# The sum of the exponentials as 16 more rows of the value products

## The chip, the cores and the metric

The kernel runs on one core of a Trainium2 chip. The metric is the device time of one execution in microseconds (us), lower is better. A core has four engines that compute (TensorE or PE, VectorE or DVE, ScalarE or ACT, GpSimd or POOL) and SyncE (SP), which issues most transfers. Each engine works through its own queue in order, and they meet through semaphores: an instruction that has not got its semaphore holds everything behind it on its engine.

## What is computed

4,096 tokens of width 256 go through an attention over the 16 heads of each token (not over other tokens), a residual and a layer norm, then a mixture of eight experts, two for each token, again with a residual and a layer norm. The change lies in the attention:

```python
att = jnp.einsum('bthd,btgd->bthg', q, k) / jnp.sqrt(jnp.float32(Dh))
att = jax.nn.softmax(att, axis=-1)
out = jnp.einsum('bthg,btgd->bthd', att, v)
out = out.reshape(B, T, D)
return out @ Wout + bout
```

For a token h and g run over 16 heads and d over 16 elements: 256 scores, and 256 sums over g of 16 products each.

## The kernel before

The tokens are 32 tiles of 128, one token to a partition. A first stage, to about 430 us, does attention, first layer norm and routing; a second one runs 71 blocks of expert rows; a third gathers, projects and normalises. The change concerns the first stage only, which is a software pipeline written out by hand: `slots` counts slots, and in each slot every engine takes one step for its own tile. `tile_of(m, j, lag, ...)` gives the tile: in one slot GpSimd multiplies queries by keys for tile t (`sprod`, L827), TensorE adds these up to scores for tile t-1 (L485), VectorE does maxima and differences for tile t-1 (`smax`, L1021; `sdiff`, L1031) and the values for tile t-2, ScalarE the exponential of tile t-1 and the layer norm of tile t-4. Order within an engine is the order of the code.

VectorE's part for tile t2 = t-2 was: `zsum`, the sum of the exponentials over g, out of the PSUM bank `ps_p` (L983); `lraw`, eight gate logits of tile t-4, which the trace shows as ps_o<-ps_y,lx (L991); `vprod`, 4,096 products of exponentials and values (L998); the reciprocal `zinv` of zsum (L1010); smax and sdiff of the next tile; the value sum `osum` over g (L1053); and `onorm`, osum times zinv (L1078). Each of zsum, zinv, osum and onorm raises the semaphore `norm_step` by one.

lraw waits among others for the first step of the layer norm of its tile, the copy `res` that ScalarE makes out of `ps_y`:

```python
if live4:
    dve.wait_ge(y_ready, t4 + 1)
    dve.wait_ge(ln_step, LN * t4 + 1)
    dve.wait_ge(lx_copied, t4 + 1)
```

ScalarE's slot begins with that layer norm for tile t-4: res with a row sum (L647), `neg_mean` (L649), the squares (L651), `veps` (L655). Then come the gate exponential `gexp` in slots with routing (L660), copies out of PSUM (L668, L674), the exponential of tile t-1 (L682), copies of queries and of keys and values for the next tile (L689, L696), the normalised tile `x1` (L709, x in the trace), which waits for GpSimd's `rstd` (L837), and in every fourth slot a cast of 2,048 expert weights, `w_hi` (L715). Every fourth slot of VectorE (first in the eleventh) also routes four tiles: some 25 small instructions from L957 to L1072, among them gz (L974), which waits for gexp, `vsum_eps` (L1038), and `posi` (L1072), for which GpSimd's sends (L793) wait. GpSimd also forms the rest of the weights, `w_lo` (L841), in two slots of four.

Of the kernel before, what the change touches and what calls it, by code (L numbers as in the profile page):

```python
# [22 lines left out]
ALU = mybir.AluOpType  # L23
ACT = mybir.ActivationFunctionType
AX = mybir.AxisListType

P = 128
N, D = 4096, 256
# [44 lines left out]
def postln_kernel(nc, d, out):  # L73

    with ExitStack() as ctx:
# [6 lines left out]
        def sem(name):  # L82
            return ctx.enter_context(nc.semaphore(name))
# [31 lines left out]
        def sb1(name, shape, dt=F32):  # L115
            return stage1.enter_context(nc.sbuf_tensor(name, shape, dt))
# [10 lines left out]
        sdiff = sb1("sdiff", [P, 2, HG])  # L127
        zsum = sb1("zsum", [P, H])
        zinv = sb1("zinv", [P, H])
        vprod = sb1("vprod", [P, HG, H])  # L130
        onorm = sb1("onorm", [P, 2, D])
# [93 lines left out]
        osum = ps_o[:, 0:D]  # L225
        lraw = ps_o[:, D:D + U * E].rearrange("p (t e) -> p t e", e=E)
        lscaled = ps_o[:, 320:352].rearrange("p (t e) -> p t e", e=E)
        pos8 = ps_o[:, 352:384].rearrange("p (t e) -> p t e", e=E)
        wg_sum = ps_o[:, 384:392]
        topf = ps_o[:, 392:400].rearrange("p (t s) -> p t s", s=TOPK)  # L230
        posf = ps_o[:, 412:420].rearrange("p (t s) -> p t s", s=TOPK)
        gmax, gzinv, vinv = ps_o[:, 400:404], ps_o[:, 404:408], ps_o[:, 408:412]

# [20 lines left out]
        max_ready, diff_ready = sem("max_ready"), sem("diff_ready")  # L254
        exp_ready = sem("exp_ready")
        vprod_ready = sem("vprod_ready")
# [33 lines left out]

        NORM, LN = 4, 4
        GROUPS = [(t, GT) for t in range(0, T - GT, GT)] + [(T - GT, GT - 1), (T - 1, 1)]
# [332 lines left out]
        def _(act):  # L625
# [5 lines left out]
            def slot(m, j, steady):  # L631
# [45 lines left out]
                if live:  # L677
                    act.wait_ge(diff_ready, t + 1)
                    if past(1):
                        act.wait_ge(norm_step, NORM * (t - 1) + 1)  # L680
                        act.wait_ge(vprod_ready, t)
                    act.activation(ps_p[:, 0:HG], sdiff[:, jt % 2], ACT.Exp, scale=QUARTER).then_inc(exp_ready, 1)  # L682
# [16 lines left out]
                if live:  # L699
                    act.wait_ge(rstd_ready, t + 1)  # L700
                    if past(1):
                        act.wait_ge(x1_ready, t)
                    if past(U):
                        act.wait_ge(route_step, ROUTED[m * 2 + (j - 6) // GT - 1])
                    inverse = rstd[:, jt:jt + 1]
                    act.activation(mean_shift[:, jt:jt + 1], neg_mean[:, jt % 2:jt % 2 + 1], ACT.Copy, scale=inverse).then_inc(shift_step, 1)
                    act.wait_ge(shift_step, t + 1)

                    act.activation(x1[:, t, 0:D], res[:, jt % 2], ACT.Identity, bias=mean_shift[:, jt:jt + 1],  # L709
                                   scale=inverse).then_inc(x1_ready, 1)  # L710

                if j % GT == 2 and (steady or m * 2 + j // GT < NG):
# [195 lines left out]
        def _(dve):  # L908
# [23 lines left out]
            def slot(m, j, steady):  # L932
# [45 lines left out]

                if live2:
                    dve.wait_ge(exp_ready, t2 + 1)  # L980
                    if past2(1):
                        dve.wait_ge(norm_step, NORM * t2)
                    dve.tensor_reduce(zsum[:], ps_p[:, 0:HG].rearrange("p (h g) -> p h g", h=H), AX.X,  # L983
                                      ALU.add).then_inc(norm_step, 1)
                if live4:
# [6 lines left out]
                if routed:  # L992
                    dve.wait_ge(route_step, at + 7)
                    dve.tensor_tensor(score[:, 0:n], gexp[:, 0:n], gzinv[:, 0:n].rearrange("p (t o) -> p t o", o=1).broadcast_to([P, n, E]),
                                      ALU.mult).then_inc(route_step, 1)
                if live2:
                    dve.wait_ge(kv_copied, t2 + 1)
                    dve.tensor_tensor(  # L998
                        vprod[:].rearrange("p (h d) g -> p h d g", h=H),
                        ps_p[:, 0:HG].rearrange("p (h o g) -> p h o g", h=H, o=1).broadcast_to([P, H, DH, H]),  # L1000
                        kv[:, jt2 % GT, D:].rearrange("p (o d g) -> p o d g", o=1, g=H).broadcast_to([P, H, DH, H]),
                        ALU.mult).then_inc(vprod_ready, 1)
                if routed:
                    dve.wait_ge(route_step, at + 8)
                    after_waits(dve)
                    for i in range(n):
                        dve.max(top[:, i], score[:, i]).then_inc(route_step, 1)
                if live2:
                    dve.wait_ge(norm_step, NORM * t2 + 1)
                    dve.reciprocal(zinv[:], zsum[:]).then_inc(norm_step, 1)  # L1010
                if routed:
# [15 lines left out]
                if live1:  # L1027
                    dve.wait_ge(max_ready, t1 + 1)
                    if past1(2):
                        dve.wait_ge(exp_ready, t1 - 1)  # L1030
                    dve.tensor_tensor(sdiff[:, b1].rearrange("p (h g) -> p h g", h=H),  # L1031
# [19 lines left out]
                if live2:  # L1051
                    dve.wait_ge(vprod_ready, t2 + 1)
                    dve.tensor_reduce(osum, vprod[:], AX.X, ALU.add).then_inc(norm_step, 1)  # L1053

# [19 lines left out]
                if live2:  # L1074
                    dve.wait_ge(norm_step, NORM * t2 + 3)
                    if past2(2):
# [165 lines left out]
```

## Time and profile before

| | before |
|---|---|
| time, median of 3 runs (lowest to highest) | 735.62 us (734.55 to 735.69) |
| profiled execution: time, span | 735.14 us, 733.3 us |
| first stage, VectorE's products and sums | 35 to 410 us |
| busy over the span | PE 87%, DVE 81%, POOL 72%, ACT 40% |
| value sum L1053, 32 times | 141.3 us, 4.416 each |
| value products L998, 32 times | 141.2 us, 4.413 each |
| score products L827, 32 times | 229.3 us, 7.167 each |

Times in the timeline are microseconds from the start of the span: the start of an instruction, its duration, its engine and line, what it writes and reads, and in brackets how long the engine stood idle before it and what released it. Small instructions overlap their neighbours, so what one costs is read from start to start. Busy shares are an average over stages with different limits.

### The profile page before, as it was taken

The numbers are of one execution on the slowest core, as the hardware profiler recorded it, in microseconds if no ns is written. First come the engines' busy times: TensorE is split into PE (matmuls) and PEld (weight loads), VectorE is DVE, ScalarE is ACT, GpSimd is POOL, SyncE is SP. The second block draws the span as 40 slices with busy tenths as digits, with TensorE's granted clock in tenths as the row PEclk, the third lists the DMA queues.
The fourth block names the chain that finished last, engine by engine and source line by source line (L and its number), as shares of the span: only waits on it lengthen the run. The fifth ranks groups of instructions, "written<-read, shape, count | busy, mean of one in ns | idle before, by whom it ended". The sixth has DMA issues, their size and how long they took to land.

```text
span 733.3 us, 12569 instructions
## 1 busy us (share of the span) xinstructions
PE 636.2 (87%) x3418; PEld 455.6 (62%) x3441; DVE 594.1 (81%) x994; ACT 295.6 (40%) x747; POOL 530.1 (72%) x461
## 2 busy tenths in 40 slices
PE   5899999989998998998976307999999999939894
PEld 3688888878786877786855103444544444518784
DVE  1299999999999999999999534887878887835994
ACT  2224434434343433434323213555555555512564
POOL 3888959898989898989994443666666666637772
PEclk9999999999999999999997657999999999977998
DMA  6311201302212113131101832444444444449962
GB/s 208 80 57 30 82 25 32 116 30 72 73 58 96 49 41 105 39 105 38 36 22 47 306 116 61 150 138 141 137 150 136 146 131 148 135 161 384 360 230 87
DMA packets 48306, 83.57 MB, mean 114 GB/s; under 512 B 6606, under 2 KB 30926, under 8 KB 47215
## 3 DMA queue, kind: packets, MB, share of 16 engines
q1 hardware_dynamic: 33038, 45.71, 20.2%
q0 software_dynamic: 8816, 27.21, 10.3%
q10 hardware_dynamic: 6384, 9.84, 3.8%
q8 instruction: 31, 0.51, 0.3%
q14 instruction: 37, 0.30, 0.1%
HBM read 49.50 MB, written 33.24 MB: 113 GB/s over the span
## 4 chain that ended last, share of the span: by engine, by line
PE 33%; issue 23%; DVE 19%; POOL 18%; DMA 3%; ACT 1%; POOLq 0%; SPq 0%; DVEq 0%; ACTq 0%
DVE ps_o L1053 11%; POOL sprod L827 9%; PE ps_kv L586 4%; PE ps_q L586 4%; PE ps_s L586 4%; PE ps_t L586 4%; PE ps_p L586 4%; PE ps_y L586 4%; PE ps_s L485 3%; POOL w_raw L897 3%; POOL w_lo L841 2%; PE ps_o L570 2%; POOL routed_x L793 2%; DMA routed_x<-x,posi 1%; DMA sprod<-routed_g 1%
## 5 line engine op out<-in xcount | busy, mean ns | idle before, releaser
L485 PE MATMUL ps_s<-sprod,eye 128*128 128x256 f32 x1024 | 233.2, 387 | 18.3 <-POOL sprod L827 16.1
L827 POOL TENSOR_TENSOR sprod<-qt,kv 128x4096 f32<-128x4096 f32 x32 | 229.3, 7167 | 23.1 <-ACT kv L696 19.7
L485 PEld LDWEIGHTS ps_s<-sprod,eye 128*128 128x128 f32 x1024 | 195.7, 193 | 52.1 <-POOL sprod L827 19.7
L1053 DVE TENSOR_REDUCE ps_o<-vprod 128x256 f32<-128x4096 f32 x32 | 141.3, 4416 | 0.0
L998 DVE TENSOR_TENSOR vprod<-ps_p,kv 128x4096 f32<-128x4096 f32 x32 | 141.2, 4413 | 0.0
L875 POOL TENSOR_TENSOR w_raw<-kv,w_raw 128x256 bf16<-128x256 f32 x71 | 46.0, 648 | 72.6 <-ACT w_raw L737 72.5
L793 POOL DMA_INDIRECT routed_x<-x,posi x64 | 64.1, 1002 | 39.9 <-POOL x L805 21.9
L885 POOL DMA_INDIRECT routed_g<-vprod,row_id x71 | 71.3, 1004 | 15.7 <-issue 10.8
L731 ACT COPY xtok<-ps_o 128x512 bf16<-128x512 bf16 x71 | 41.6, 586 | 82.2 <-PE ps_o L570 82.2
L668 ACT COPY ot<-ps_t 128x256 f32<-128x256 f32 x32 | 11.9, 372 | 148.2 <-PE ps_t L504 113.2
L897 POOL TENSOR_TENSOR w_raw<-sprod 128x512 f32<-128x512 f32 x32 | 39.9, 1270 | 7.9 <-DMA sprod<-routed_g 6.7
L570 PEld LDWEIGHTS ps_o<-eye_b,w_raw 128*128 128x128 bf16 x284 | 21.8, 99 | 30.9 <-issue 13.3
L570 PE MATMUL ps_o<-eye_b,w_raw 128*128 128x128 bf16 x284 | 27.9, 221 | 12.9 <-POOL w_raw L875 11.7
L531 PE MATMUL ps_y<-wout,ot 128*128 128x264 f32 x128 | 36.1, 405 | 1.8 <-ACT ot L668 1.8
L531 PEld LDWEIGHTS ps_y<-wout,ot 128*128 128x128 f32 x128 | 24.8, 197 | 19.1 <-issue 13.5
L841 POOL TENSOR_TENSOR w_lo<-w_raw,w_hi 128x512 bf16<-128x512 f32 x32 | 36.3, 1150 | 0.0
L513 PE MATMUL ps_q<-wq,xt 128*128 128x264 f32 x128 | 35.0, 397 | 0.0
L737 ACT CAST w_raw<-kv 128x256 bf16<-128x256 f32 x71 | 28.9, 407 | 14.0 <-DMA kv<-routed_x 14.0
L1021 DVE TENSOR_REDUCE smax<-ps_s 128x16 f32<-128x256 f32 x32 | 11.9, 373 | 27.0 <-PE ps_s L485 27.0
L519 PE MATMUL ps_kv<-wup,lat 65*128 65x512 f32 x64 | 33.7, 607 | 0.0
L682 ACT ACTIVATE ps_p<-sdiff 128x256 f32<-128x256 f32 x32 | 12.4, 387 | 49.9 <-DVE sdiff L1031 49.5
L1131 DVE TENSOR_TENSOR ps_kv<-ps_kv,sprod 128x512 f32<-128x512 f32 x24 | 16.7, 696 | 15.8 <-PE ps_kv L586 15.6
(202 smaller groups left out, 1221.2 us busy)
## 6 DMA issues: line engine op xcount, KB each, us to landing
sprod<-routed_g SPq DMA_DIRECT2D x32, 512.0 KB, 7.4
kv<-routed_x SPq DMA_DIRECT2D x71, 129.0 KB, 2.3
w_raw<-in_w_dram SPq DMA_DIRECT2D x8, 1024.0 KB, 5.2
xtok<-in_x_dram SPq DMA_DIRECT2D x32, 128.0 KB, 2.1
sprod<-in_b_dram ACTq DMA_DIRECT2D x8, 512.0 KB, 9.3
out_dram<-vprod ACTq DMA_DIRECT2D x8, 512.0 KB, 4.1
xt<-in_xT_dram SPq DMA_DIRECT2D x31, 128.0 KB, 2.2
routed_x<-pad SPq DMA_DIRECT2D x11, 129.0 KB, 3.7
```

Source lines behind the costliest of these rows:

```text
L485: mm = pe.matmul(ps_s[:, 0:HG], eye[:], sprod[:, b, k], start=(k == 0), stop=(k == DH - 1))
L531: pe.matmul(ps_y[:, 0:D + E], ot[:, c], wout[:, c], start=(c == 0), stop=False)
L570: tr = pe.transpose(ps_xt[:, at:at + P], xsplit[:, jb, s, c * P:(c + 1) * P], eye_b[:])
L586: mm = pe.matmul(hidden_bank[jb][half][:], xts[:, jb, x, kc], w[:, bass.ds(e, 1), at:at + HID].rearrange("p o n -> p (o n)"), start=(n == ...
L793: pool.indirect_dma_start(routed_x, bass.IndirectOffsetOnAxis(ap=posi[:, q % 2, n, s:s + 1], axis=0), x1[:, t], None).then_inc(sent[s][n], 16)
L827: pool.tensor_tensor(sprod[:, b].rearrange("p d (h g) -> p d h g", h=H), qr, kr, ALU.mult).then_inc(sprod_ready, 1)
L841: pool.tensor_tensor(w1_lo[:, bass.ds(g, 1), c * 512:(c + 1) * 512].rearrange("p o n -> p (o n)"), w1_raw[:, c * 512:(c + 1) * 512], w1_hi ...
L875: pool.tensor_tensor(xsplit[:, jb, 1], xrow[:, b % 6, 0:D], xsplit[:, jb, 0], ALU.subtract).then_inc(x_lo_done, 1)
L885: pool.indirect_dma_start(routed_g, bass.IndirectOffsetOnAxis(ap=row_id[:, b % 6:b % 6 + 1], axis=0), grow[:, b % 4], None).then_inc(g_out ...
L897: pool.tensor_tensor(mixed_g[:, t % 4], yg[:, jt, 0], yg[:, jt, 1], ALU.add).then_inc(mixed, 1)
L998: dve.tensor_tensor(vprod[:].rearrange("p (h d) g -> p h d g", h=H), ps_p[:, 0:HG].rearrange("p (h o g) -> p h o g", h=H, o=1).broadcast_t ...
L1053: dve.tensor_reduce(osum, vprod[:], AX.X, ALU.add).then_inc(norm_step, 1)
```

## The change

zsum and its instruction go. Instead `vprod` gets 16 more rows of 16 per token, 272 in place of 256, and the exponentials themselves stand in them, so that the value sum gives zsum as its last 16 outputs, in the PSUM bank `ps_o`. ScalarE writes them: after x1, ahead of the cast, it computes the exponential of tile t-1 a second time out of sdiff, into vprod. This write waits until the value sum of the tile before has read vprod; the value sum waits for it by a new semaphore, `weights_copied`; and sdiff's buffer is free when the second exponential has read it. The reciprocal moves behind the value sum. vprod now waits itself for the first exponential and for the sum before it. `norm_step` counts three steps for a tile. The other parts of ps_o move up by 16 elements.

```diff
-        vprod = sb1("vprod", [P, HG, H])
+        vprod = sb1("vprod", [P, HG + H, H])
...
+        zsum = ps_o[:, D:D + H]
...
-        NORM, LN = 4, 4
+        NORM, LN = 3, 4
...
                     if past(1):
-                        act.wait_ge(norm_step, NORM * (t - 1) + 1)
                         act.wait_ge(vprod_ready, t)
...
+                t, jt, live, past = tile_of(m, j, 1, steady)
+                if live:
+                    if past(1):
+                        act.wait_ge(norm_step, NORM * (t - 1) + 1)
+                    act.activation(vprod[:, HG:HG + H].rearrange("p h g -> p (h g)"), sdiff[:, jt % 2], ACT.Exp, scale=QUARTER).then_inc(weights_copied, 1)
...
-                if live2:
-                    dve.wait_ge(exp_ready, t2 + 1)
-                    if past2(1):
-                        dve.wait_ge(norm_step, NORM * t2)
-                    dve.tensor_reduce(zsum[:], ps_p[:, 0:HG].rearrange("p (h g) -> p h g", h=H), AX.X,
-                                      ALU.add).then_inc(norm_step, 1)
...
                 if live2:
+                    dve.wait_ge(exp_ready, t2 + 1)
+                    if past2(1):
+                        dve.wait_ge(norm_step, NORM * t2 - 2)
                     dve.wait_ge(kv_copied, t2 + 1)
...
-                if live2:
-                    dve.wait_ge(norm_step, NORM * t2 + 1)
-                    dve.reciprocal(zinv[:], zsum[:]).then_inc(norm_step, 1)
...
                     if past1(2):
-                        dve.wait_ge(exp_ready, t1 - 1)
+                        dve.wait_ge(weights_copied, t1 - 1)
...
                     dve.wait_ge(vprod_ready, t2 + 1)
-                    dve.tensor_reduce(osum, vprod[:], AX.X, ALU.add).then_inc(norm_step, 1)
+                    dve.wait_ge(weights_copied, t2 + 1)
+                    if past2(1):
+                        dve.wait_ge(norm_step, NORM * t2)
+                    dve.tensor_reduce(ps_o[:, 0:D + H], vprod[:], AX.X, ALU.add).then_inc(norm_step, 1)
+                    dve.wait_ge(norm_step, NORM * t2 + 1)
+                    dve.reciprocal(zinv[:], zsum).then_inc(norm_step, 1)
```

VectorE before, from the value sum of one tile through an ordinary slot (no routing) to the last step ahead of the next sum; the names in brackets are the semaphores waited for:

```order
L1053 TENSOR_REDUCE ps_o<-vprod 128x256 [waits vprod_ready]
L1078 TENSOR_TENSOR onorm<-ps_o,zinv 128x256 [waits ot_ready,norm_step]
L983 TENSOR_REDUCE zsum<-ps_p 128x16 [waits norm_step,exp_ready]
L991 TENSOR_TENSOR ps_o<-ps_y,lx 128x8 [waits lx_copied,ln_step,y_ready]
L998 TENSOR_TENSOR vprod<-ps_p,kv 128x4096 [waits kv_copied]
L1010 RECIPROCAL zinv<-zsum 128x16 [waits norm_step]
L1021 TENSOR_REDUCE smax<-ps_s 128x16 [waits diff_ready,scores_ready]
L1031 TENSOR_TENSOR sdiff<-ps_s,smax 128x256 [waits exp_ready,max_ready]
```

VectorE in the changed kernel, the same stretch (its lines are numbered anew, the value sum is L1055):

```order
L1055 TENSOR_REDUCE ps_o<-vprod 128x272 [waits norm_step,weights_copied,vprod_ready]
L1057 RECIPROCAL zinv<-ps_o 128x16 [waits norm_step]
L1082 TENSOR_TENSOR onorm<-ps_o,zinv 128x256 [waits ot_ready,norm_step]
L990 TENSOR_TENSOR ps_o<-ps_y,lx 128x8 [waits lx_copied,ln_step,y_ready]
L1000 TENSOR_TENSOR vprod<-ps_p,kv 128x4096 [waits kv_copied,norm_step,exp_ready]
L1020 TENSOR_REDUCE smax<-ps_s 128x16 [waits diff_ready,scores_ready]
L1030 TENSOR_TENSOR sdiff<-ps_s,smax 128x256 [waits weights_copied,max_ready]
```

zsum is gone, the reciprocal stands between the value sum and onorm, and lraw, with its wait for ln_step, is the first instruction behind onorm.

ScalarE before, from the end of one slot with the cast into the layer norm of the next slot:

```order
L709 ACTIVATE x<-res,mean_shift,rstd 128x256 [waits shift_step]
L715 CAST w_hi<-w_raw 128x2048 [waits w1_in]
L647 ACTIVATE res,xsum<-ps_y 128x256 [waits x1_ready,ln_step,y_ready]
L649 ACTIVATE neg_mean<-xsum 128x1 [waits ln_step]
L651 ACTIVATE junk,sqsum<-res,neg_mean 128x256 [waits ln_step]
L655 ACTIVATE veps<-sqsum,eps 128x1 [waits rstd_ready,ln_step]
```

ScalarE in the changed kernel, the same stretch:

```order
L708 ACTIVATE x<-res,mean_shift,rstd 128x256 [waits shift_step]
L715 ACTIVATE vprod<-sdiff 128x256 [waits norm_step]
L720 CAST w_hi<-w_raw 128x2048 [waits w1_in]
L647 ACTIVATE res,xsum<-ps_y 128x256 [waits x1_ready,ln_step,y_ready]
L649 ACTIVATE neg_mean<-xsum 128x1 [waits ln_step]
L651 ACTIVATE junk,sqsum<-res,neg_mean 128x256 [waits ln_step]
L655 ACTIVATE veps<-sqsum,eps 128x1 [waits rstd_ready,ln_step]
```

The second exponential (vprod<-sdiff) stands between x1 and the cast, with a wait for norm_step, and the cast and res stand behind it. In slots without a cast, res follows it directly.

## Rows read from the trace of the kernel before

**Rows 1.** By stretch: busy PE, PEld, DVE, ACT, POOL (count), clock, DMA share, GB/s.

```profile
121.00:202.00 81.00, 78.45 (x388) 64.20 (x387) 79.10 (x123) 31.52 (x103) 74.05 (x39) 0.98 0.22 71
202.00:383.00 181.00, 165.58 (x816) 134.21 (x812) 173.70 (x235) 69.07 (x213) 165.31 (x90) 1.00 0.18 60
```

**Rows 2.** Groups of GpSimd, 131 to 383 us: busy us, mean ns, idle before.

```profile
L827 POOL TENSOR_TENSOR sprod<-qt,kv 128x4096 f32<-128x4096 f32 x21 | 150.5, 7168 | 0.6
L793 POOL DMA_INDIRECT routed_x<-x,posi x42 | 42.5, 1011 | 21.4 <-POOL x L805 13.4 <-issue 3.8 <-DVE gdiff L969 2.5
```

**Rows 3.** Timeline (start us, us, engine, line, operation) of GpSimd: its last such wait.

```profile
121.50 7.16 POOL L827 TENSOR_TENSOR sprod<-qt,kv 128x4096 f32<-128x4096 f32 x1 [1.01 <-ACT qt L689]
```

**Rows 4.** Timeline of VectorE, an ordinary slot.

```profile
217.91 0.42 DVE L1078 TENSOR_TENSOR onorm<-ps_o,zinv 128x256 f32<-128x256 f32 x1
218.44 0.42 DVE L983 TENSOR_REDUCE zsum<-ps_p 128x16 f32<-128x256 f32 x1
218.78 0.16 DVE L991 TENSOR_TENSOR ps_o<-ps_y,lx 128x8 f32<-128x8 f32 x1
218.85 4.41 DVE L998 TENSOR_TENSOR vprod<-ps_p,kv 128x4096 f32<-128x4096 f32 x1
223.18 0.24 DVE L1010 RECIPROCAL zinv<-zsum 128x16 f32<-128x16 f32 x1
223.34 0.36 DVE L1021 TENSOR_REDUCE smax<-ps_s 128x16 f32<-128x256 f32 x1
...
224.08 4.42 DVE L1053 TENSOR_REDUCE ps_o<-vprod 128x256 f32<-128x4096 f32 x1
228.53 0.42 DVE L1078 TENSOR_TENSOR onorm<-ps_o,zinv 128x256 f32<-128x256 f32 x1
```

**Rows 5.** Timeline of ScalarE, the exponential.

```profile
213.58 0.39 ACT L682 ACTIVATE ps_p<-sdiff 128x256 f32<-128x256 f32 x1 [2.98 <-DVE sdiff L1031]
```

**Rows 6.** Timeline of ScalarE, a slot with the weight cast.

```profile
156.37 1.88 ACT L715 CAST w_hi<-w_raw 128x2048 bf16<-128x2048 f32 x1
158.15 0.38 ACT L647 ACTIVATE res<-ps_y 128x256 f32<-128x256 f32 x1
...
158.65 0.20 ACT L649 ACTIVATE neg_mean<-xsum 128x1 f32<-128x1 f32 x1
...
159.52 0.29 ACT L655 ACTIVATE veps<-sqsum,eps 128x1 f32<-128x1 f32 x1
```

**Rows 7.** Timeline of VectorE, an early slot with routing, and the next vprod.

```profile
141.24 4.42 DVE L1053 TENSOR_REDUCE ps_o<-vprod 128x256 f32<-128x4096 f32 x1
...
147.28 0.19 DVE L974 TENSOR_REDUCE gz<-gexp 128x4 f32<-128x32 f32 x1 [0.30 <-ACT gexp L660]
...
148.09 4.42 DVE L998 TENSOR_TENSOR vprod<-ps_p,kv 128x4096 f32<-128x4096 f32 x1
...
155.09 4.42 DVE L1053 TENSOR_REDUCE ps_o<-vprod 128x256 f32<-128x4096 f32 x1
...
161.24 4.41 DVE L998 TENSOR_TENSOR vprod<-ps_p,kv 128x4096 f32<-128x4096 f32 x1
```

**Rows 8.** Timeline of VectorE, a late slot with routing, and the next vprod.

```profile
240.03 0.20 DVE L957 TENSOR_TENSOR ps_o<-ps_o,rstd 128x32 f32<-128x32 f32 x1 [0.46 <-ACT x L709]
...
241.70 0.18 DVE L974 TENSOR_REDUCE gz<-gexp 128x4 f32<-128x32 f32 x1 [0.71 <-ACT gexp L660]
...
248.70 0.82 DVE L1038 TENSOR_SCALAR vsum_eps<-vsum 128x4 f32<-128x4 f32 x1
...
250.17 4.42 DVE L1053 TENSOR_REDUCE ps_o<-vprod 128x256 f32<-128x4096 f32 x1
...
256.60 4.41 DVE L998 TENSOR_TENSOR vprod<-ps_p,kv 128x4096 f32<-128x4096 f32 x1
```

**Rows 9.** Timeline of GpSimd beside it.

```profile
242.32 7.16 POOL L827 TENSOR_TENSOR sprod<-qt,kv 128x4096 f32<-128x4096 f32 x1
```

**Rows 10.** Timeline of GpSimd, the last routed tiles.

```profile
400.94 0.96 POOL L793 DMA_INDIRECT routed_x<-x,posi  x1 [1.63 <-DVE posi L1072]
```

More of the change, by code:

```diff
@@ L127, in postln_kernel @@
         sdiff = sb1("sdiff", [P, 2, HG])
-        zsum = sb1("zsum", [P, H])
         zinv = sb1("zinv", [P, H])
-        vprod = sb1("vprod", [P, HG, H])
+        vprod = sb1("vprod", [P, HG + H, H])
         onorm = sb1("onorm", [P, 2, D])
@@ L225, in postln_kernel @@
         osum = ps_o[:, 0:D]
[L226 to L232, printed above, removed]
+        zsum = ps_o[:, D:D + H]
+        lraw = ps_o[:, D + H:D + H + U * E].rearrange("p (t e) -> p t e", e=E)
+        lscaled = ps_o[:, 336:368].rearrange("p (t e) -> p t e", e=E)
+        pos8 = ps_o[:, 368:400].rearrange("p (t e) -> p t e", e=E)
+        wg_sum = ps_o[:, 400:408]
+        topf = ps_o[:, 408:416].rearrange("p (t s) -> p t s", s=TOPK)
+        posf = ps_o[:, 428:436].rearrange("p (t s) -> p t s", s=TOPK)
+        gmax, gzinv, vinv = ps_o[:, 416:420], ps_o[:, 420:424], ps_o[:, 424:428]
         wout_t = vprod_all[:, 0:NC * D].rearrange("p (c n) -> p c n", c=NC)
@@ L254, in postln_kernel @@
         max_ready, diff_ready = sem("max_ready"), sem("diff_ready")
-        exp_ready = sem("exp_ready")
+        exp_ready, weights_copied = sem("exp_ready"), sem("weights_copied")
         vprod_ready = sem("vprod_ready")
@@ L996, in slot @@
                 if live2:
+                    dve.wait_ge(exp_ready, t2 + 1)
+                    if past2(1):
+                        dve.wait_ge(norm_step, NORM * t2 - 2)
                     dve.wait_ge(kv_copied, t2 + 1)
                     dve.tensor_tensor(
-                        vprod[:].rearrange("p (h d) g -> p h d g", h=H),
+                        vprod[:, 0:HG].rearrange("p (h d) g -> p h d g", h=H),
                         ps_p[:, 0:HG].rearrange("p (h o g) -> p h o g", h=H, o=1).broadcast_to([P, H, DH, H]),
@@ L1074, in slot @@
                 if live2:
-                    dve.wait_ge(norm_step, NORM * t2 + 3)
+                    dve.wait_ge(norm_step, NORM * t2 + 2)
                     if past2(2):
```

## The prediction, before the changed kernel was run

> **What bounds the kernel now.** I read the busy time by stretch first, then the idle time of each engine's groups, then single slots of the timeline. One slot is one pass of the first stage's loop, in which every engine works on its own tile of the pipeline. The change lies in this stage alone, and the reader is to see there that two engines are full at once. From 121 to 202 us VectorE is busy 79.1 of 81 us; from 202 to 383 it is busy 173.7 and GpSimd 165.3 of 181 [rows 1]. GpSimd's share understates it: from 131 to 383 us its score products stood idle for 0.6 us in all, and its indirect DMAs for 21.4 us in 42, mostly the gap behind its own small copy [rows 2]. Its last real wait for another engine ends at 121.50, for a ScalarE copy [rows 3]. From there GpSimd's chain is packed, and what VectorE gains does not move it. VectorE in turn is packed: an ordinary slot lasts 10.62 us from one onorm to the next (217.91 to 228.53), and nothing in it is an idle wait for another engine [rows 4]. Only the late slots with routing wait, 0.46 us for ScalarE's x1 and 0.71 us for the gate exponential, where the early ones wait 0.30 [rows 7, 8]. So GpSimd sets the late part, with VectorE close behind, and a VectorE slot that gets much longer takes over.
>
> **VectorE's own work.** Below, R is the end of the value sum. Removed: the zsum, which costs 0.34 us from start to start, and the reciprocal's old place, 0.16 [rows 4]. Also gone is the zsum's wait for onorm: onorm to lraw was 0.87 us and should be about 0.34, what 256 elements need start to start when nothing waits (as zsum to lraw) [rows 4]. Added: 256 elements in the value sum. From 0.42 us for 256 elements and 4.42 for 4,096 the slope is 1.04 ns an element, so 0.27 us, and the sum lasts 4.69. The reciprocal now stands between the sum and onorm and waits for the sum: 0.24 for itself and 0.03 for each release (the sum ends at 228.50, onorm starts at 228.53) [rows 4]. By itself VectorE would go from R to the next vprod in 0.03 + 0.24 + 0.03 + 0.34 + 0.07 = 0.71 us instead of 0.97 (217.91 less 0.03, to 218.85), then 5.07 us to the sum (5.23 less 0.16), then 4.69: 10.47 us per ordinary slot, 0.15 less than before.
>
> **The new chain through ScalarE.** This is the term that decides. The second exponential overwrites rows that the previous sum reads, so it waits for R; it stands at the end of ScalarE's slot, and behind it on ScalarE's queue come the weight cast in every fourth slot and then the first step of the next layer norm, the copy res. VectorE's lraw of the next slot waits for that first step, and vprod is queued behind lraw. A loop closes: sum, second exponential, (cast), res, lraw, vprod, sum. Before, res ran long ahead of lraw.
>
> Its length: release 0.03; the exponential 0.39, of which the next instruction overlaps 0.10 (the cast ends at 158.25 and res starts at 158.15) [rows 5, 6]. Then res, whose step is visible 0.50 later (158.15 to 158.65) [rows 6], 0.03 to lraw and 0.07 to vprod. In an ordinary slot vprod starts at R + 0.92: later than VectorE's own 0.71. The slot becomes 0.92 + 5.07 + 4.69 = 10.68, that is +0.06 instead of -0.15. With the cast, 1.78 us more from cast to res (156.37 to 158.15) [rows 6], vprod starts at R + 2.70 and the slot lasts 12.46. Seven casts bear on this. The first falls before any routing: 12.46 against 10.62, +1.84. The others follow a routed slot, whose tail already parted R and vprod: 1.73 us (159.51 to 161.24) in two early ones, so 11.38 before and +1.08 each [rows 7]; 2.01 us (254.59 to 256.60) in four later ones, 11.66 before and +0.80 each [rows 8].
>
> A slot with routing also meets ScalarE: res at R + 0.32, 1.37 us to veps, some 0.2 to the gate exponential behind it and 0.26 to VectorE's gz, an estimate from the same rows: gz at R + 2.15 [rows 6]. From gz to vprod took 0.81 us and loses about 0.27 with the zsum; vprod to the sum took 7.00 and loses 0.12 of the reciprocal's 0.23, since the index search waits for the maxima anyway [rows 7]. The slot becomes 2.69 + 6.88 + 4.69 = 14.26. The early ones lasted 13.85 (141.24 to 155.09) [rows 7], so +0.41 in two. The late ones were longer by what they waited: 0.46 for x1, 0.41 more for gz, and 0.66 because vsum_eps lasted 0.82 and ended (249.52) as GpSimd's score product ended (249.48) [rows 8, 9]; they took about 15.4. If VectorE runs later than GpSimd these three waits go: -1.1 each, in three slots; two more, at 202 and 395 us, carry part of them, and I take -0.2 each. This is the weakest term: if vsum_eps still meets a score product, 0.66 each comes back, 2 us.
>
> The Trainium skill (SBUF — State Buffer, Who interferes with whom) says that VectorE's one-input scalar operations in a two-port mode and GpSimd exclude each other for a whole instruction. The 0.82 us of vsum_eps agrees with it; it would leave the 2 us in place if the phases of the two engines stayed as they are.
>
> **The sum.** Over the 30 slots from the first sum to the last routed one: start +0.1 (a longer sum, less a slot without logits); 15 ordinary x 0.06 = +0.9; first cast +1.84; two early casts +2.16; four late casts +3.2; two early routed +0.82; two partial -0.4; three late routed -3.3; and +0.27 for the reciprocal ahead of the last routing. In all +5.6 us. Of this some 3.4 us arise before 121 us, on the way to the copies for which GpSimd then waits [rows 3], and shift its whole packed chain; the rest VectorE collects later, when it is the later of the two. The end of the stage follows VectorE already: the last sends wait 1.63 us for its posi [rows 10], so the shift reaches the end. The stage behind is untouched. The bounds: 3.4 us if GpSimd alone carries the shift, some 8 if vsum_eps stays blocked.
>
> The profiled execution lasted 735.14 us with a span of 733.3, and 735.14 + 5.6 = 740.7. That run lies 0.48 below the median of the three shown, 735.62; against the median the sum gives 741.2, which I predict.
>
> **The rivals.** First, the loop through ScalarE has slack and nothing gets slower. It decides on one point: whether the step of res is there by R + 0.61 in ordinary slots, and by R + 1.7 behind the cast, where VectorE needs about that long to the next lraw. Then VectorE's gains and the longer routed slots cancel, GpSimd sets the time and only the reciprocal ahead of the last routing (0.27) and the second exponential before the last gate exponential (0.3) remain: +0.6, 736.2. For it: ScalarE is busy 31.5 of 81 us [rows 1]. Against: its busy share does not count, the order on its queue does, and a cast alone is 1.88 us [rows 6].
>
> Second, the second exponential costs more than the first, because it writes SBUF, or its release takes longer. Bounds: 0.3 from its start to the next instruction's, as here, and 0.5, if it had to be finished and seen like res before neg_mean [rows 6]. At +0.2 in each of 29 slots the loop grows by 5.8: 747. Against it, the first exponential has the same shape and input [rows 5].
>
> Third, faster: VectorE is the pace all along and the moved reciprocal costs no more than before. Then each slot gains 0.53 for zsum and its wait, gives 0.27 for the sum, and 30 slots give 30 x -0.26 = -7.8: 727.8. Rows 2 speak against it, since GpSimd's packed chain leaves no room for it, and so does the loop.
>
> [...]
>
> **How the numbers follow.** A measurement of this kernel can tell 0.2%, 1.5 us, from no change. Forecast (the loop paces VectorE, 738.5 to 744): 0.75. First rival, 736: 0.10. Second, 747, and what else lengthens the loop: 0.12. Third, faster: 0.03. The range 738.0 to 746.0 leaves out the first and third rivals and half of the second's tail. Faster 0.03, same 0.10, slower 0.87.
>
> **What would show it.** In the profile after: lraw waits idle for ScalarE's res, about 0.2 us in ordinary slots and near 1 to 2 us in slots behind the cast; vprod starts at R + 0.9 and R + 2.7; the sum lasts 4.69; the second exponential starts 0.03 behind R; the waits for x1 in routed slots are gone; GpSimd's sprod near 121.5 starts some 3.4 us later and then stays packed. I am wrong if lraw does not wait, if GpSimd's products wait for ScalarE again late in the stage, or if the late routed slots keep their 15.4 us.

## The result and the profile after

The changed kernel takes 747.93 us (median of 4 runs, 746.96 to 750.28) against 735.62 us for the kernel before (734.55 to 735.69). The ratio is 1.0176, with a 95% interval of 1.0149 to 1.0202: slower by 12.3 us. The forecast was slower by 5.6 us, with a range that ended at 746.0. The profiled execution of the changed kernel is its longest, 750.28 us with a span of 748.5; it stands 15.14 us above the profiled one of before (735.14). All times of the traces below are compared between these two executions.

By stretch (columns as in [rows 1]), the changed kernel:

```profile
121.00:202.00 81.00, 78.08 (x370) 64.09 (x369) 76.94 (x93) 33.84 (x108) 72.12 (x40) 0.96 0.23 71
202.00:383.00 181.00, 168.14 (x825) 136.63 (x824) 171.00 (x240) 73.33 (x224) 163.67 (x91) 0.98 0.18 59
```

VectorE falls from 79.10 to 76.94 and from 173.70 to 171.00 us, and GpSimd loses about 2 us in each stretch: both now wait. ScalarE is still busy for only 0.4 of the time, and it is the engine they wait for. The view by stretch doesn't tell that; the timelines do.

VectorE (start us, us, engine, line, operation, idle before and who ended it): a slot with the weight cast, an ordinary slot, a late slot with routing, and the sum of the last slot that routes four tiles, with its posi. They answer to [rows 4, 7, 8]:

```profile
160.31 4.68 DVE L1055 TENSOR_REDUCE ps_o<-vprod 128x272 f32<-128x4352 f32 x1
...
167.69 0.17 DVE L990 TENSOR_TENSOR ps_o<-ps_y,lx 128x8 f32<-128x8 f32 x1 [1.20 <-ACT res L647]
167.83 4.42 DVE L1000 TENSOR_TENSOR vprod<-ps_p,kv 128x4096 f32<-128x4096 f32 x1
...
221.73 4.68 DVE L1055 TENSOR_REDUCE ps_o<-vprod 128x272 f32<-128x4352 f32 x1
226.45 0.26 DVE L1057 RECIPROCAL zinv<-ps_o 128x16 f32<-128x16 f32 x1
226.74 0.42 DVE L1082 TENSOR_TENSOR onorm<-ps_o,zinv 128x256 f32<-128x256 f32 x1
227.31 0.17 DVE L990 TENSOR_TENSOR ps_o<-ps_y,lx 128x8 f32<-128x8 f32 x1 [0.15 <-ACT res L647]
227.45 4.42 DVE L1000 TENSOR_TENSOR vprod<-ps_p,kv 128x4096 f32<-128x4096 f32 x1
231.79 0.41 DVE L1020 TENSOR_REDUCE smax<-ps_s 128x16 f32<-128x256 f32 x1
...
232.58 4.68 DVE L1055 TENSOR_REDUCE ps_o<-vprod 128x272 f32<-128x4352 f32 x1
...
250.27 0.19 DVE L979 TENSOR_REDUCE gz<-gexp 128x4 f32<-128x32 f32 x1 [0.54 <-ACT gexp L660]
...
257.04 0.16 DVE L1037 TENSOR_SCALAR vsum_eps<-vsum 128x4 f32<-128x4 f32 x1
...
404.48 4.68 DVE L1055 TENSOR_REDUCE ps_o<-vprod 128x272 f32<-128x4352 f32 x1
...
410.42 0.17 DVE L1076 CAST posi<-ps_o 128x8 uint32<-128x8 f32 x1 [0.28 <-DVE ps_o L1069]
```

With R for the end of the value sum: in the ordinary slot R is 226.41, lraw stands idle for res until 227.31, and vprod starts at R + 1.04. The slot lasts 10.85 us (221.73 to 232.58). Behind the cast R is 164.99, lraw waits 1.20 us, and vprod starts at R + 2.84. In the late routed slot x1 is no longer waited for, and vsum_eps lasts 0.16 us instead of 0.82.

ScalarE beside it, and the end of the stage. The first five rows answer to [rows 5, 6]:

```profile
165.03 0.42 ACT L715 ACTIVATE vprod<-sdiff 128x256 f32<-128x256 f32 x1 [3.35 <-DVE ps_o L1055]
165.35 1.88 ACT L720 CAST w_hi<-w_raw 128x2048 bf16<-128x2048 f32 x1
167.14 0.38 ACT L647 ACTIVATE res<-ps_y 128x256 f32<-128x256 f32 x1
...
226.45 0.42 ACT L715 ACTIVATE vprod<-sdiff 128x256 f32<-128x256 f32 x1 [2.53 <-DVE ps_o L1055]
226.77 0.36 ACT L647 ACTIVATE res<-ps_y 128x256 f32<-128x256 f32 x1
...
409.20 0.42 ACT L715 ACTIVATE vprod<-sdiff 128x256 f32<-128x256 f32 x1 [4.18 <-DVE ps_o L1055]
409.53 0.37 ACT L647 ACTIVATE res<-ps_y 128x256 f32<-128x256 f32 x1
...
410.88 0.29 ACT L655 ACTIVATE veps<-sqsum,eps 128x1 f32<-128x1 f32 x1
```

The second exponential starts 0.04 us behind R each time, having waited 2.5 to 4.2 us for it, and res stands right behind it or behind the cast. That is the loop: sum, exponential, (cast), res, lraw, vprod, sum.

GpSimd's groups from 131 to 383 us (columns as in [rows 2]), the two that are shown there:

```profile
L832 POOL TENSOR_TENSOR sprod<-qt,kv 128x4096 f32<-128x4096 f32 x21 | 150.5, 7169 | 2.2 <-ACT qt L688 1.5 <-issue 0.2
L798 POOL DMA_INDIRECT routed_x<-x,posi x42 | 42.5, 1011 | 21.4 <-POOL x L810 16.8 <-issue 3.7 <-ACT x L708 0.8
```

And its timeline, where the first row answers to [rows 3], the second to [rows 9] and the one at 414.15 to [rows 10]:

```profile
125.69 7.16 POOL L832 TENSOR_TENSOR sprod<-qt,kv 128x4096 f32<-128x4096 f32 x1 [1.51 <-ACT qt L688]
...
247.92 7.17 POOL L832 TENSOR_TENSOR sprod<-qt,kv 128x4096 f32<-128x4096 f32 x1
...
411.26 0.57 POOL L842 TENSOR_TENSOR rstd<-veps,mhalf 128x1 f32<-128x1 f32 x1 [10.85 <-ACT veps L655]
...
414.15 0.96 POOL L798 DMA_INDIRECT routed_x<-x,posi  x1 [0.30 <-issue]
...
422.18 0.18 POOL L810 COPY x<-second 128x2 f32<-128x2 f32 x1 [3.28 <-DMA routed_x<-x,posi]
...
430.23 0.57 POOL L842 TENSOR_TENSOR rstd<-veps,mhalf 128x1 f32<-128x1 f32 x1
```

From 125.69 on its score products are packed again (the 1.5 us idle in the group is the wait ahead of that very product), 4.19 us later than before. The end of the stage is where it looks different. The same piece of GpSimd's timeline in the kernel before, around the send that [rows 10] show:

```profile
396.74 0.57 POOL L837 TENSOR_TENSOR rstd<-veps,mhalf 128x1 f32<-128x1 f32 x1 [5.56 <-ACT veps L655]
...
409.29 0.19 POOL L805 COPY x<-second 128x2 f32<-128x2 f32 x1 [1.57 <-DMA routed_x<-x,posi]
...
415.33 0.57 POOL L837 TENSOR_TENSOR rstd<-veps,mhalf 128x1 f32<-128x1 f32 x1
```

Before, that send waited 1.63 us for posi. After, posi is there at 410.59 (410.42 + 0.17) and the send starts at 414.15: it no longer waits for posi, but for the rstd ahead of it on GpSimd's queue, which starts at 411.26 and had itself waited 10.85 us for ScalarE's veps. Between the two stand a copy and the last send of the tiles before.

**Where the 15.14 us lie.** The sum of the last slot that routes four tiles, its posi and the res of tile 29, in the kernel before, from the timelines of VectorE and ScalarE:

```profile
394.55 4.42 DVE L1053 TENSOR_REDUCE ps_o<-vprod 128x256 f32<-128x4096 f32 x1
...
399.93 0.17 DVE L1072 CAST posi<-ps_o 128x8 uint32<-128x8 f32 x1 [0.28 <-DVE ps_o L1065]
```

```profile
395.00 0.36 ACT L647 ACTIVATE res<-ps_y 128x256 f32<-128x256 f32 x1
```

This sum, called the last routed one here, ends at 409.16 (404.48 + 4.68) instead of 398.97 (394.55 + 4.42): the loop has collected 10.19 us. The last rstd but one starts at 430.23 instead of 415.33, which is 14.90: 4.71 more in the tail of the stage. What lies behind it, the expert stage above all, adds the last 0.24.

### The profile page after: what moved, and what is told of

The parts are those of the page before. It is cut to its first block, busy times and chain, and to the rows that moved or that the text cites. A ratio compares the mean times of both kernels' runs of the same rounds, so it can differ in the third digit from the quotient of the medians.

```text
span 748.5 us, 12601 instructions
## 1 busy us (share of the span) xinstructions
PE 637.7 (85%) x3418; PEld 458.0 (61%) x3441; DVE 596.9 (80%) x962; ACT 306.4 (41%) x779; POOL 530.4 (71%) x461
## 4 chain that ended last, share of the span: by engine, by line
PE 37%; issue 25%; POOL 19%; DVE 9%; DMA 5%; ACT 3%; POOLq 1%; SPq 0%; DVEq 0%; ACTq 0%
PE ps_s L485 18%; POOL sprod L832 6%; POOL routed_g L890 5%; DVE ps_o L1055 5%; POOL w_raw L902 3%; POOL routed_x L798 2%; PE ps_q L513 2%; PE ps_s L586 2%; PE ps_t L586 2%; PE ps_q L586 2%; PE ps_kv L519 2%; PE ps_p L586 2%; PE ps_y L586 2%; PE ps_kv L586 2%; DMA routed_x<-x,posi 1%
## 5 line engine op out<-in xcount | busy, mean ns | idle before, releaser
L485 PE MATMUL ps_s<-sprod,eye 128*128 128x256 f32 x1024 | 237.9, 392 | 9.8 <-POOL sprod L832 6.5
L485 PEld LDWEIGHTS ps_s<-sprod,eye 128*128 128x128 f32 x1024 | 199.3, 197 | 43.7 <-POOL sprod L832 8.1
L1055 DVE TENSOR_REDUCE ps_o<-vprod 128x272 f32<-128x4352 f32 x32 | 149.9, 4683 | 0.0
L715 ACT ACTIVATE vprod<-sdiff 128x256 f32<-128x256 f32 x32 | 13.3, 417 | 86.0 <-DVE ps_o L1055 86.0
L543 PE MATMUL ps_r<-member,before_b 128*128 128x8 bf16 x32 | 3.4, 172 | 34.5 <-DVE member L1043 34.5
```

What stands on the lines that cost most here:

```text
L485: mm = pe.matmul(ps_s[:, 0:HG], eye[:], sprod[:, b, k], start=(k == 0), stop=(k == DH - 1))
L1055: dve.tensor_reduce(ps_o[:, 0:D + H], vprod[:], AX.X, ALU.add).then_inc(norm_step, 1)
```

## The experiments

The theory is the loop: the second exponential waits for the previous sum on ScalarE's queue, and res and lraw are queued behind it. A second part of it is the tail: the exponential of the last tile (31) holds the layer norm of tile 29 and with it GpSimd's last sends. The rivals are that the second exponential itself, the longer value sum or the reciprocal's new place costs the time. In the table, the first column of times is the shift of R in the last routed slot against before, the second how much more the last rstd but one was shifted, both from the timelines of the profiled executions. The first column includes what an execution was off by already at its first value sum: -0.49 to +0.45 us, and +1.39 in cast_first. What lies behind that rstd is in neither column; it was between 2.17 us shorter and 0.32 longer than in the profiled execution of before.

| run | loop, us | tail, us | median, us | ratio to before (95%) |
|---|---|---|---|---|
| the changed kernel | +10.19 | +4.71 | 747.93 | 1.0176 (1.0149 to 1.0202) |
| exp_behind_norm | +0.08 | +0.28 | 734.47 | 1.0003 (0.9986 to 1.0021) |
| cast_first | +3.54 | +4.58 | 741.58 | 1.0090 (1.0059 to 1.0121) |
| lraw_behind_vprod | +1.46 | +5.01 | 739.44 | 1.0066 (1.0048 to 1.0083) |
| last_exp_behind_norm | +10.75 | +0.73 | 744.06 | 1.0123 (1.0090 to 1.0155) |
| exp_alone_waits | +4.73 | +5.47 | 743.86 | 1.0136 (1.0107 to 1.0165) |
| exp_alone_free | +0.20 | -0.92 | 733.85 | 1.0011 (0.9992 to 1.0029) |
| reciprocal_moved | +1.31 | +0.30 | 736.07 | 1.0027 (1.0010 to 1.0044) |
| two_row_sets | +0.46 | +0.12 | 735.14 | 1.0014 (0.9998 to 1.0030) |

The first four experiments ran beside runs of the kernel before with a median of 734.27, the last four with 734.06; the ratios are taken against these.

### exp_behind_norm: the second exponential later on ScalarE's queue

The changed kernel, with the second exponential behind the layer norm and the gate exponential of the next slot, so that it holds nothing up.

```diff
                     act.activation(gexp[:, 0:size], gdiff[:, 0:size], ACT.Exp).then_inc(gexp_ready, 1)
+                t, jt, live, past = tile_of(m, j, 2, steady)
+                if live:
+                    if past(1):
+                        act.wait_ge(norm_step, NORM * (t - 1) + 1)
+                    act.activation(vprod[:, HG:HG + H].rearrange("p h g -> p (h g)"), sdiff[:, jt % 2], ACT.Exp, scale=QUARTER).then_inc(weights_copied, 1)
...
-                t, jt, live, past = tile_of(m, j, 1, steady)
-                if live:
...
-                    act.activation(vprod[:, HG:HG + H].rearrange("p h g -> p (h g)"), sdiff[:, jt % 2], ACT.Exp, scale=QUARTER).then_inc(weights_copied, 1)
```

> The changed kernel with one move: the second exponential stands behind the layer norm and the gate exponential of the next slot instead of ahead of the cast and of res. Loop theory (sum, second exponential, cast, res, lraw, vprod): lraw no longer waits, vprod starts about 0.8 us after the sum in ordinary slots (1.04 in the changed kernel) and the casts cost nothing; also the late wait of GpSimd's rstd before the last sends goes. Time 735 to 737. Rival (VectorE's own longer work, the sum over 272 rows and the reciprocal behind it, made the time): little changes, 745 or more.

It gives 734.47 us, a little below the 735 to 737 that were expected: the whole loss is gone, with the longer sum, the second exponential and the moved reciprocal all still there. On VectorE, an ordinary slot and the routing step behind the next ones:

```profile
217.72 0.26 DVE L1057 RECIPROCAL zinv<-ps_o 128x16 f32<-128x16 f32 x1
...
218.36 0.16 DVE L990 TENSOR_TENSOR ps_o<-ps_y,lx 128x8 f32<-128x8 f32 x1
218.43 4.41 DVE L1000 TENSOR_TENSOR vprod<-ps_p,kv 128x4096 f32<-128x4096 f32 x1
...
248.12 1.05 DVE L1037 TENSOR_SCALAR vsum_eps<-vsum 128x4 f32<-128x4 f32 x1
```

From R (217.69) to vprod is 0.74 us, where the prediction had 0.71 for VectorE by itself, and lraw waits for nothing. The ordinary slot is 10.55 us, 0.07 shorter than before. That is not gained. GpSimd's score products stand idle for 0.6 us in 21, just as in [rows 2], and VectorE gives its time back in the routed slots. The early ones last 14.18 and 14.20 us instead of 13.85, since the longer sum and the reciprocal ahead of the routing add more than the missing zsum saves: a routed slot and the three behind it take 46.6 us together, against 46.5 before. In the late ones (15.73 instead of 15.48) vsum_eps lasts 1.05 us and ends (249.17) as GpSimd's product ends (249.12).

### cast_first: the weight cast ahead of the second exponential

```diff
+                if j % GT == 2 and (steady or m * 2 + j // GT < NG):
...
+                    act.copy(w1_hi[:, g], w1_raw[:]).then_inc(w1_hi_done, 1)
                 t, jt, live, past = tile_of(m, j, 1, steady)
...
-                if j % GT == 2 and (steady or m * 2 + j // GT < NG):
...
-                    act.copy(w1_hi[:, g], w1_raw[:]).then_inc(w1_hi_done, 1)
```

> The changed kernel with the weight cast ahead of the second exponential. Loop theory: the 1.8 us of the cast leave the loop in seven slots, vprod follows the sum by some 1.9 us in them instead of 2.84 (the first by 1.04); ordinary slots keep 10.85 us, and the late wait of the last sends stays: 740 to 742. Rival (the instruction itself and its write to SBUF cost the time, wherever it stands): no change, 747 to 748.

741.58 us, in the middle of what the loop theory expected. ScalarE in the slot of the cast:

```profile
159.90 1.88 ACT L714 CAST w_hi<-w_raw 128x2048 bf16<-128x2048 f32 x1
163.35 0.42 ACT L720 ACTIVATE vprod<-sdiff 128x256 f32<-128x256 f32 x1 [1.57 <-DVE ps_o L1055]
163.68 0.37 ACT L647 ACTIVATE res<-ps_y 128x256 f32<-128x256 f32 x1
```

The cast now lies in the time in which the exponential waits anyway. The slots behind it shrink from 12.65 to 11.29 and 11.56 us, and the ordinary ones stay at 10.85. The tail is as long as in the changed kernel. The first value sum of this execution ended 1.39 us later than before already (47.58 against 46.19): its first scores came 1.13 us later from TensorE, ahead of any second exponential, and the rest is the longer sum. From there the loop collects 2.15 us (3.54 - 1.39), where the changed kernel collects 10.24 from its own first sum. So some 8 us of the loop hang on the cast being queued behind a waiting instruction.

### lraw_behind_vprod: VectorE no longer queues vprod behind lraw

```diff
-                if live4:
...
-                    dve.tensor_tensor(lraw[:, jt4], ps_y[:, D:D + E], lx[:, jt4], ALU.add).then_inc(lraw_ready, 1)
...
                         ALU.mult).then_inc(vprod_ready, 1)
+                if live4:
...
+                    dve.tensor_tensor(lraw[:, jt4], ps_y[:, D:D + E], lx[:, jt4], ALU.add).then_inc(lraw_ready, 1)
```

> The changed kernel with lraw behind vprod on VectorE, ScalarE's order untouched. Loop theory: VectorE is freed, slots back to about 10.6 us, while the wait of GpSimd's rstd before the last sends (some 4.7 us) stays: 740 to 742. Rival (what counts is that ScalarE is late with its copies for GpSimd and TensorE, not lraw): no change, 746 to 748.

739.44 us, a little below what was expected of it. The loop is cut on its other side: from R to vprod takes 0.67 us, the ordinary slot 10.55, and R is only 1.46 us late at the last routed slot. What remains is the tail, 5.01 us, and GpSimd shows it:

```profile
402.52 0.57 POOL L842 TENSOR_TENSOR rstd<-veps,mhalf 128x1 f32<-128x1 f32 x1 [10.60 <-ACT veps L655]
```

The wait for veps is as long as in the changed kernel (10.85), though the loop is gone: the two losses are separate.

### last_exp_behind_norm: only the last tile's second exponential moved

```diff
+                if m * U + j == T + 3:
+                    act.wait_ge(norm_step, NORM * (T - 2) + 1)
+                    act.activation(vprod[:, HG:HG + H].rearrange("p h g -> p (h g)"), sdiff[:, (T - 1) % 2], ACT.Exp, scale=QUARTER).then_inc(weights_copied, 1)
...
-                if live:
+                if live and t < T - 1:
                     if past(1):
```

> The changed kernel; only the second exponential of the last tile (tile 31) stands behind the layer norm of the next slot. If the stage's last 4.7 us come from that one wait (res of tile 29 behind it, so rstd, so GpSimd's sends), 743 to 744.5. If they come from elsewhere (transfers, the clock): 747 to 748.

744.06 us, as expected: 3.9 less than the changed kernel for one instruction moved in one slot of 32. ScalarE and then GpSimd at the end of the stage:

```profile
405.47 0.36 ACT L647 ACTIVATE res<-ps_y 128x256 f32<-128x256 f32 x1
...
409.75 0.42 ACT L664 ACTIVATE vprod<-sdiff 128x256 f32<-128x256 f32 x1 [2.63 <-DVE ps_o L1059]
```

```profile
407.20 0.57 POOL L846 TENSOR_TENSOR rstd<-veps,mhalf 128x1 f32<-128x1 f32 x1 [6.25 <-ACT veps L655]
...
411.97 0.96 POOL L802 DMA_INDIRECT routed_x<-x,posi  x1 [2.19 <-DVE posi L1080]
```

The layer norm of tile 29 runs 4 us ahead of the sum, and the sends wait for posi again. The tail is down from 4.71 to 0.73 us and the loop is as it was. So the tail is shown to come from that one exponential.

### exp_alone_waits and exp_alone_free: the second exponential alone, with and without its wait

The kernel before, which keeps its zsum and its value sum of 256 rows, with a second exponential added at the place that the change gives it. It writes 16 rows that nobody reads. In exp_alone_waits it waits for the previous value sum; exp_alone_free leaves out that line, the wait for norm_step, and has the rest.

```diff
+                t, jt, live, past = tile_of(m, j, 1, steady)
+                if live:
+                    if past(1):
+                        act.wait_ge(norm_step, NORM * (t - 1) + 3)
+                        act.wait_ge(weights_copied, t)
+                    act.activation(vprod[:, HG:HG + H].rearrange("p h g -> p (h g)"), sdiff[:, jt % 2], ACT.Exp, scale=QUARTER).then_inc(weights_copied, 1)
```

> The kernel before, with the second exponential alone: same place on ScalarE, same wait for the value sum, written into 16 more rows of vprod that nobody reads (so it is extra work, and the sum stays at 256 rows, with zsum and the reciprocal where they were). Loop theory: the casts stand in the loop (+1.9, 2 x 1.1, 4 x 0.8 us), ordinary slots gain under 0.1 each because zsum fills most of the wait, late routed slots shrink by 1 each, the last sends wait 4.7: 8 to 11 us over before. Rival (VectorE's own part of the change made the time): within 1 us of before.

> As exp_alone_waits, but the second exponential does not wait for the value sum (nobody reads its rows), so that only the instruction itself is added, 32 times 0.42 us of ScalarE. Loop theory: the wait is the cost, not the instruction: within 1.5 us of before. Rival (ScalarE's work or its writes to SBUF cost it): like exp_alone_waits.

With the wait the kernel takes 743.86 us, 9.8 above the runs of before beside it, as expected; without it 733.85, the same as before. ScalarE with the wait, and then without it:

```profile
223.71 0.42 ACT L717 ACTIVATE vprod<-sdiff 128x256 f32<-128x256 f32 x1 [2.27 <-DVE ps_o L1060]
224.03 0.37 ACT L647 ACTIVATE res<-ps_y 128x256 f32<-128x256 f32 x1
```

```profile
215.46 0.40 ACT L716 ACTIVATE vprod<-sdiff 128x256 f32<-128x256 f32 x1
215.76 0.36 ACT L647 ACTIVATE res<-ps_y 128x256 f32<-128x256 f32 x1
```

The instruction costs ScalarE 0.30 to 0.32 us until the next one starts, and nobody notices it. The wait makes all the difference between these two runs: behind the cast vprod starts at R + 2.78 here too, though the value sum is as short and the reciprocal where it was before. The ordinary slot stays at 10.63 us, since the zsum still keeps VectorE until R + 0.98. The wait alone is thus 9.8 us, less than the 12.3 of the whole change. In the changed kernel the slots are 0.22 us longer than here, ordinary ones (10.85 against 10.63) and those behind the cast (12.65 against 12.43), above all by the longer sum (4.68 instead of 4.42), which stands in the loop too; with the loop open, as in exp_behind_norm, the same sum costs nothing.

### reciprocal_moved: the reciprocal behind the value sum alone

```diff
-                if live2:
-                    dve.wait_ge(norm_step, NORM * t2 + 1)
-                    dve.reciprocal(zinv[:], zsum[:]).then_inc(norm_step, 1)
...
                     dve.tensor_reduce(osum, vprod[:], AX.X, ALU.add).then_inc(norm_step, 1)
+                    dve.wait_ge(norm_step, NORM * t2 + 2)
+                    dve.reciprocal(zinv[:], zsum[:]).then_inc(norm_step, 1)
```

> The kernel before with the reciprocal behind the value sum and nothing else. It shows what VectorE's side of the change costs where it is visible: onorm 0.3 us after the sum instead of 0.03, 0.16 saved in the old place, 0.13 more per ordinary slot. GpSimd sets the stage from 121 us on, so most is hidden: 0 to 1.5 us over before. If VectorE set the stage alone it would be 32 x 0.13 = 4 us.

736.07 us, 2.0 above before, where at most 1.5 was expected. VectorE at the new place:

```profile
220.24 0.25 DVE L1052 RECIPROCAL zinv<-zsum 128x16 f32<-128x16 f32 x1
220.53 0.42 DVE L1077 TENSOR_TENSOR onorm<-ps_o,zinv 128x256 f32<-128x256 f32 x1
...
225.80 0.41 DVE L1018 TENSOR_REDUCE smax<-ps_s 128x16 f32<-128x256 f32 x1
```

At the new place it costs 0.29 us (onorm starts at 220.53 instead of right behind the sum), and at the old one it saves 0.11, since smax, now right behind vprod, lasts 0.41 instead of 0.36. The slot is 10.80, 0.18 longer than before.

### two_row_sets: the wait stays, but for the sum two tiles back

The changed kernel with two sets of 16 rows, one on each side of the 256. Even tiles sum rows 0 to 271, odd ones 16 to 287, and the second exponential needs the sum of two tiles back. In the code b2 is 0 for even tiles and 1 for odd ones.

```diff
-        vprod = sb1("vprod", [P, HG + H, H])
+        vprod = sb1("vprod", [P, HG + 2 * H, H])
...
-                    if past(1):
-                        act.wait_ge(norm_step, NORM * (t - 1) + 1)
+                    if past(2):
+                        act.wait_ge(norm_step, NORM * (t - 2) + 1)
+                    rows = (HG + H) * (jt % 2)
...
-                    dve.tensor_reduce(ps_o[:, 0:D + H], vprod[:], AX.X, ALU.add).then_inc(norm_step, 1)
+                    dve.tensor_reduce(ps_o[:, H * b2:H * b2 + D + H], vprod[:, H * b2:H * b2 + HG + H], AX.X, ALU.add).then_inc(norm_step, 1)
...
```

> The changed kernel with two sets of 16 rows for the exponentials, one on each side of the products; even tiles sum rows 0 to 271, odd tiles 16 to 287. The second exponential then waits for the sum two tiles back, which has long ended, at its old place ahead of cast and res. Loop theory: no loop, slots of about 10.5 us, time as before or up to 1 us below: 733.5 to 735.5 where before is 734.3. Rival (the place of the instruction on ScalarE's queue costs, wait or not): 738 or more.

735.14 us, as expected and equal to before within the interval. On ScalarE nothing waits at the old place in the queue any more:

```profile
226.48 0.40 ACT L716 ACTIVATE vprod<-sdiff 128x256 f32<-128x256 f32 x1
226.79 0.36 ACT L647 ACTIVATE res<-ps_y 128x256 f32<-128x256 f32 x1
```

It removes both losses at once, as exp_behind_norm does. No run beats the kernel before: with the loop open, VectorE's ordinary slot is 0.07 us shorter, its routed slots are longer, GpSimd's products are packed (0.6 us idle here too), and the time is the same.

## Why the prediction was right and wrong

**Right: the direction and the mechanism.** The loop through ScalarE was called the term that decides, and exp_alone_waits, exp_alone_free and two_row_sets show it by itself: the wait is the cost, the instruction is not. Its signs are there as they were named: lraw waits 0.15 us in ordinary slots and 1.20 behind the cast, the sum lasts 4.68 (4.69 predicted), x1 is no longer waited for, and gz comes at R + 2.16 (2.15 predicted). GpSimd is packed from 125.69, 4.2 us later, where 3.4 were forecast.

**Right: vsum_eps.** It was called the weakest term, and the three late routed slots went from 15.48 to 14.42 us (-1.06 each, -1.1 predicted). The size owes something to luck: the slot was to be 14.26 after and 15.4 before, and the two errors, 0.16 and 0.08, partly cancel. The two partly waiting slots, where some of the same waits were to go (-0.4 together), became longer by 0.28. The Trainium skill (SBUF — State Buffer, Who interferes with whom) has VectorE's two-port operations and GpSimd excluding each other for a whole instruction. The durations of vsum_eps agree: 0.16 us where no product of GpSimd runs, as at 257.04 (one had ended at 255.09), 0.82 inside a product in the kernel before, and 1.05 in exp_behind_norm, where VectorE comes to it earlier in the product; both of these end within 0.05 us of the product. That the operation runs in such a mode is in no row.

**Wrong in size: the length of the loop.** Between the 15.14 us of the two profiled executions and the 5.6 of the forecast lie 9.5: 4.9 in the loop, 4.4 in the tail and 0.2 behind it. In the loop, the step that failed is "in an ordinary slot vprod starts at R + 0.92" and the slot of 10.68 built on it. The mechanism stands; its terms were each a few hundredths short. From the rows above, predicted against measured: release 0.03 and 0.04; exponential to res 0.29 and 0.32; res to lraw 0.53 and 0.54; lraw to vprod 0.07 and 0.14. Together 0.92 and 1.04. Then vprod to the sum is 5.13 instead of 5.07: the reciprocal's old place gave back 0.11 and not 0.16, as reciprocal_moved shows with smax. The slot is 10.85 instead of 10.68, and a few hundredths count 30 times:

| slots | predicted, us | measured, us |
|---|---|---|
| start | +0.1 | -0.12 |
| 15 ordinary | +0.9 | +3.48 |
| first cast | +1.84 | +2.04 |
| 2 early casts | +2.16 | +2.56 |
| 4 late casts | +3.2 | +4.00 |
| 2 early routed | +0.82 | +1.12 |
| 2 partly waiting routed | -0.4 | +0.28 |
| 3 late routed | -3.3 | -3.17 |
| sum | +5.3 | +10.19 |

The measured column is the difference of each slot, from sum end to sum end, in the two timelines; the start is the first sum's own shift (-0.05) and the first slot (-0.07). More than half of the 4.9 us missing here is in the ordinary slots, for which the forecast was nearly nothing. The bound of "some 8 if vsum_eps stays blocked" did not cover it, because no bound was put on the durations themselves. This alone would have left the time in the forecast range: last_exp_behind_norm, which has the loop and hardly any tail, takes 744.06, 9.8 above the runs of before beside it; 741.2 was the forecast and 746.0 the end of its range.

**Wrong: the tail.** With it the time left the range. The step that failed is "the last sends wait 1.63 us for its posi, so the shift reaches the end". It takes for granted that posi stays last. Before, res of tile 29 ran at 395.00, 4 us ahead of R; in the changed kernel the exponential of tile 31 waits for R at 409.16 and holds res back to 409.53. The first of the last four sends then starts at R + 4.99 instead of R + 1.97, which is 3.0 us, and its copies for the second send wait longer for transfers, another 1.7 (3.28 against 1.57). The whole is 4.71, of which the prediction had only the 0.27 of the moved reciprocal. That term is borne out by posi itself, which starts at R + 1.26 instead of R + 0.96; the tails of the runs without the wait cannot settle it, as they lie between -0.92 and +0.73. In routed slots the prediction followed ScalarE's steps from res to veps and on to the gate; it did not follow veps to GpSimd's rstd, which is queued ahead of the sends.

**The rivals.** Slack in the loop (736) is excluded by exp_alone_waits. The dearer second exponential (747) comes near the measured time, but for another reason: from its start to res it is 0.32 us, near the lower of the rival's two bounds (0.3 and 0.5), and the instruction alone is 1.0011 (0.9992 to 1.0029). VectorE as the pace with 0.26 gained in each slot (728) is excluded by exp_behind_norm and two_row_sets: with the loop open the ordinary slot is 0.07 shorter, the routed ones are longer, and the kernel is no faster. The Trainium skill (VectorE: DVE Perf Modes, Rules for kernel authors) advises to lower the count of VectorE's operations and not that of semaphores. Here that gained nothing: one VectorE operation less in each slot left the time as it was with the loop open (1.0003 and 1.0014), and with the wait through ScalarE's queue the change cost 1.8%.

**Open.** The profiled execution lies 2.35 us above the median of the four, and the two parts (10.19 and 4.71) are those of that execution; which of them is smaller in the others isn't known. last_exp_behind_norm, with the same loop, collects 10.75 us against 10.19, while what lies behind the last rstd but one differs by up to 2.5 us between the profiled executions; so the difference may lie in the expert stage, but no run shows it. Why the copies at the end wait 1.7 us longer for the transfers wasn't tried; the four runs in which rstd waited more than 10 us for veps all show such a wait, of 3.13 to 4.07 us against 1.57 before.

## What to carry to other kernels

A wait put on an engine with low busy time was paid here by everything queued behind it: ask what stands next on that queue and who waits for it, in the ordinary slot, in the slot with extra work, and in the last slots, where the queue's order meets other work. When a buffer is overwritten in place and its reader is late in the slot, a second set of rows or a later place in the queue can take the whole loss away, as both did here. A forecast that multiplies a chain by 30 slots needs bounds on each of its durations, since 0.17 us per slot was 5 us.

## What the runs showed that was not expected

smax costs more right behind the long vprod than elsewhere: it lasts 0.41 us there and 0.36 behind the reciprocal, so that taking the reciprocal (0.16 from start to start) out from between saves 0.11 us. And the step from lraw to vprod is 0.14 us in the changed kernel, where lraw has waited for res and vprod itself carries waits for three semaphores. It is 0.07 in exp_behind_norm, with the same waits on vprod but none that lasts on lraw, and 0.08 in exp_alone_waits behind the cast (165.86 to 165.94), where lraw waited 0.96 us but vprod carries one wait. Perhaps it takes both; that was not tried by itself.
